# Summing four embedding rows of a token: POOL's additions from four buffers, or accumulating gathers into one

## The chip, the cores and the metric

One core of one Trainium2 chip runs the whole program. Five engines take part: PE (matmul), DVE (vector), ACT (scalar), POOL (which also issues the indirect DMAs) and SP (which issues plain DMAs). Each runs its own list of instructions in order and waits on semaphores. The metric is the time of one execution on the device, in microseconds.

## The reference

The kernel computes a small multimodal network for 16 samples (`B = 16`), float32 throughout. Each sample has 512 text tokens and 16 image patches, and a hidden width of 192. The part that matters is how a text token is embedded:

```python
word_e = word_table[word_ids]
seg_e = seg_table[seg_ids]
modal_e = modalities_table[modalities_ids]
npi_e = npi_table[npi_ids]
posi_e = posi_table[posi_ids]
age_e = _time2vec(age_tau, age_w, age_b, age_w0, age_b0)
delay_e = _time2vec(delays_tau, delay_w, delay_b, delay_w0, delay_b0)
emb = word_e + seg_e + posi_e + modal_e + delay_e + age_e + npi_e
emb = _layer_norm(emb, ln_gamma, ln_beta, LN_EPS)
```

`_time2vec` is a sine of an affine function of one number per token (and one linear column). After the embedding come a layer norm, an attention with 64 landmarks and an iterated pseudo-inverse, and a mixture of 64 experts with soft routing.

## The kernel before

The program is a row of blocks, one after the other: setup (to about 59 us), landmarks (to about 770 us), pseudo-inverse, attention, experts, combine. The change lies in the first two.

The landmark stage takes one sample in a turn, 16 turns. A sample's 512 tokens lie as four tiles of 128 partitions (`TT = 4`). Three tables and a fourth one of the 64 sums of a modality row and a segment row (`pair_dram`, made in the setup) are gathered by indirect DMAs that POOL issues: `gather_rows` (L248), 4 tiles x 4 tables = 16 gathers for a sample, each 128 rows of 768 bytes, into `got[128, 4 tiles, 4 tables, 192]`. The first sample's gathers are issued in the setup (L326), those of sample b + 1 in the landmark stage after sample b has been summed (L627 to L630).

`sum_rows` (L614) on POOL adds up a sample in four instructions: L616 adds tables 0 and 1 to tables 2 and 3 (128 x 1536), L619 adds the two halves into `emb` (128 x 768), L623 and L625 add the sines of age and delay from `whole`. L616 waits for all 16 gathers; L619 waits until DVE has read the former sample's `emb` (L920, semaphore `summed`); L623 waits for ACT's sines (L783).

DVE works on two samples in a turn: for the present one the scores and probabilities (L939, L947, L956, L964, L1019), for the next ones the angles (L892), their fractions (L906), the moments and layer norm of the embedding (L913 to L924) and the second moments, woven between. A turn's order is fixed by hand: L939 (sums of `hnT` over the landmark windows), L906, L913 to L156 (moments of `emb` of the next sample), L947 and L948 (`ql`), L920 and L924 (four instructions each, one for a tile), L956 on (`sim2` of the present sample), six rounds of L964 and L1019. PE's first part of a turn turns `hn` (L657), makes keys, queries and values (L668, L677, L690) and then `sim2` (L700) and the scores (L711). ACT copies from PSUM, and computes the exponentials (L854), the rounding of the angles (L779, which waits until the sum that reads the last sines is done) and the sines (L783).

L608 copies a sample's indices; L611 is an addition of one column that nothing reads, put ahead of the gathers, behind the wait for that copy.

Of the kernel before, what the change touches and what calls it, by code (L numbers as in the profile page):

```python
# [10 lines left out]
ALU = mybir.AluOpType  # L11
# [4 lines left out]
P = 128  # L16
# [157 lines left out]
def build(nc, t):  # L174
    with ExitStack() as ctx:
        def sb(name, shape, dt=F32, where=ctx):
            return where.enter_context(nc.sbuf_tensor(name, shape, dt))

        def sem(name):
            return ctx.enter_context(nc.semaphore(name))  # L180
# [21 lines left out]
        with ExitStack() as three:  # L202
# [3 lines left out]
            with ExitStack() as two:  # L206
# [19 lines left out]
                c.got = sb("got", [P, TT, 4, H], where=two)  # L226
                c.gathered = sem("gathered")
# [20 lines left out]
def gather_rows(gp, c, t):  # L248

    for k in range(TT):  # L250
        for r, table in enumerate(("L0_txt_word_table", "L0_txt_npi_table", "L0_txt_posi_table", None)):
            gp.indirect_dma_start(out=c.got[:, k, r, :], out_offset=None, in_=t[table] if table else c.pair_dram,
                                  in_offset=bass.IndirectOffsetOnAxis(ap=c.idx_b[:, r, k:k + 1], axis=0)
                                  ).then_inc(c.gathered, 16)


def setup(nc, c, t, sb, sem):
# [34 lines left out]
    with nc.Block() as block:  # L292
# [25 lines left out]
        def _(gp):  # L318
# [7 lines left out]
            gather_rows(gp, c, t)  # L326
# [232 lines left out]
def landmarks(nc, c, t, sb, sem):  # L559
# [30 lines left out]
    summed, paired, emb_in = sem("lm_summed"), sem("lm_paired"), sem("lm_emb_in")  # L590
# [10 lines left out]
    with nc.Block() as block:  # L601
        @block.gpsimd
        def _(gp):
            spare = sb("spare", [P, 1])

            def gathers(b):

                nc.gpsimd.tensor_copy(c.idx_b[:], c.idx[:, :, bass.ds(b * TT, TT)]).then_inc(gp_done, 1)  # L608
                gp.wait_ge(gp_done, b)

                nc.gpsimd.tensor_tensor(spare[:], c.const[:, 0:1], c.const[:, 0:1], ALU.add)  # L611
                gather_rows(gp, c, t)

            def sum_rows(b):  # L614
                gp.wait_ge(c.gathered, b * (16 * 4 * TT) + 16 * 4 * TT)
                nc.gpsimd.tensor_tensor(c.got[:, :, 0:2, :], c.got[:, :, 0:2, :], c.got[:, :, 2:4, :], ALU.add).then_inc(paired, 1)  # L616
                gp.wait_ge(paired, b + 1)
                gp.wait_ge(summed, ONE + b)
                nc.gpsimd.tensor_tensor(emb[:], c.got[:, :, 0, :], c.got[:, :, 1, :], ALU.add).then_inc(halfway, 1)  # L619

                gp.wait_ge(sined, b + 1)
                gp.wait_ge(halfway, 2 * b + 1)
                nc.gpsimd.tensor_tensor(emb[:], emb[:], whole[:, :, 0, :], ALU.add).then_inc(halfway, 1)  # L623
                gp.wait_ge(halfway, 2 * b + 2)
# [1382 lines left out]
```

## Time and profile before

| | us |
|---|---|
| median of three runs | 1978.26 |
| lowest, highest | 1957.86, 2011.49 |
| span of the profiled execution | 1963.3 |
| DVE busy in the span | 1211.6 (62%) |
| PE busy in the span | 1514.3 (77%) |
| POOL busy in the span | 593.9 (30%) |

The page gives the profiled execution's span, from its first to its last instruction, and no other time of that execution. Busy shares are means over blocks with different limits; the landmark stage has to be read by itself. Times in the rows are counted from the span's start. In a timeline, a row is: start, duration, engine, line, operation, output<-inputs, shapes, count, and in brackets the idle time before it with what ended it.

### The profile page before, as it was taken

What the parts mean: (1) busy time and instruction counts of PE and PEld (TensorE: products, weight loads), DVE (VectorE), ACT (ScalarE), POOL (GpSimd) and SP (SyncE); (2) the same over time, 40 slices, a digit from 0 to 9 for tenths busy, and PEclk for the clock granted to TensorE, in tenths of its full rate; (3) what the DMA queues carried; (4) which work ended last, traced back from release to release, by engine and by line L of the source; (5) the groups of instructions that cost most, each with busy time, mean ns of one, the idle gap of its engine ahead of it and who ended that gap; (6) DMA issues with size and microseconds to landing.
All of it is one profiled execution on the core that took longest, in us unless ns stands there. A gap on an engine that the chain in (4) does not pass through costs nothing. (4 is left out here: it accounts for less than half of the span.)

```text
span 1963.3 us, 33727 instructions
## 1 busy us (share of the span) xinstructions
PE 1514.3 (77%) x10280; PEld 1095.4 (56%) x10280; DVE 1211.6 (62%) x3530; ACT 871.2 (44%) x1786; POOL 593.9 (30%) x647
## 2 busy tenths in 40 slices
PE   5177877787878787999999878988988964545458
PEld 3155655555656565999999745545545531212235
DVE  5867788888887855666656657767677740100025
ACT  1234555555555543555545456566566641101000
POOL 3577656666565400432222021101111100000003
PEclk9578889899998898899999889999999977767765
DMA  4022211222112101000010030000000009999943
GB/s 100 25 59 75 60 59 55 66 68 59 62 53 61 47 19 35 17 16 16 16 32 16 18 112 28 25 17 25 17 28 25 17 9 257 282 286 283 282 129 138
DMA packets 49607, 146.84 MB, mean 75 GB/s; under 512 B 9301, under 2 KB 21178, under 8 KB 49466
## 3 DMA queue, kind: packets, MB, share of 16 engines
q1 hardware_dynamic: 33810, 114.58, 20.3%
q0 software_dynamic: 14592, 31.67, 6.0%
q10 hardware_dynamic: 1176, 0.25, 0.1%
q8 instruction: 12, 0.20, 0.0%
q14 instruction: 17, 0.14, 0.0%
HBM read 122.04 MB, written 24.43 MB: 75 GB/s over the span
## 5 line engine op out<-in xcount | busy, mean ns | idle before, releaser
L711 PE MATMUL psum<-lm_k,lm_ql 128*128 128x512 f32 x192 | 120.9, 716 | 71.5 <-ACT lm_p L854 71.5
L1852 PE MATMUL psum<-ex_w,ex_xg 96*32 96x256 f32 (+3 forms) x512 | 74.5, 751 | 126.6 <-DMA ex_w<-in_L_ffn_b 122.5
L1137 PE MATMUL psum<-pi_r,pi_q 128*128 128x144 f32 (+1 forms) x1152 | 152.8, 284 | 2.8 <-DVE pi_r L1189 2.7
L1155 ACT ACTIVATE pi_q<-psum 128x432 f32<-128x432 f32 x192 | 102.0, 531 | 116.0 <-PE psum L1131 116.0
L1137 PEld LDWEIGHTS psum<-pi_r,pi_q 128*128 128x128 f32 x1152 | 144.4, 191 | 7.8 <-DVE pi_r L1189 7.5
L1891 DVE COPY ex_hT<-psum 128x768 f32<-128x768 f32 x16 | 15.3, 958 | 211.2 <-PE psum L1863 211.2
L668 PE MATMUL psum<-lm_hnT,late_room 96*128 96x288 f32 (+1 forms) x384 | 121.1, 475 | 9.5 <-ACT lm_hnT L773 9.5
L1131 PE MATMUL psum<-pi_ev 128*128 128x144 f32 x960 | 124.1, 286 | 0.0
L1852 PEld LDWEIGHTS psum<-ex_w,ex_xg 96*32 96x32 f32 (+1 forms) x512 | 23.1, 154 | 176.2 <-DMA ex_w<-in_L_ffn_b 103.0
L1131 PEld LDWEIGHTS psum<-pi_ev 128*128 128x128 f32 x960 | 120.3, 190 | 0.0
L1884 ACT ACTIVATE ex_hs<-psum 128x768 f32<-128x768 f32 x16 | 13.0, 811 | 235.4 <-PE psum L1852 235.4
L668 PEld LDWEIGHTS psum<-lm_hnT,late_room 96*128 96x128 f32 x384 | 83.9, 226 | 36.4 <-ACT lm_hnT L773 14.4
L854 ACT ACTIVATE lm_p<-psum,lm_small 128x576 f32<-128x576 f32 x96 | 71.1, 741 | 69.0 <-DVE lm_small L964 68.9
L1642 DVE TENSOR_REDUCE at_neg<-psum 128x12 f32<-128x768 f32 (+1 forms) x80 | 76.0, 950 | 40.4 <-PE psum L1357 34.1
L1159 ACT ACTIVATE pi_ev<-psum 128x384 f32<-128x384 f32 x160 | 78.6, 491 | 46.8 <-PE psum L1137 46.8
L1189 DVE SCALAR_TENSOR_TENSOR pi_r<-pi_ev,pi_q 128x384 f32<-128x384 f32 x160 | 92.9, 580 | 0.0
L1532 ACT ACTIVATE at_e<-at_e 128x768 f32<-128x768 f32 (+1 forms) x80 | 67.0, 837 | 57.0 <-DVE at_e L1643 56.0
L1356 PE MATMUL psum<-at_kl,at_qb 128*128 128x512 f32 (+1 forms) x160 | 84.7, 611 | 8.8 <-DMA at_qb<-q_rows 6.1
L1085 POOL TENSOR_TENSOR pi_start<-E,pi_inv_c 64x192 f32<-64x192 f32 x56 | 34.9, 622 | 178.1 <-DVE pi_r L1189 153.0
L1366 PE MATMUL psum<-const,at_e 128*128 128x128 f32 x480 | 69.4, 281 | 23.0 <-ACT at_p1T L1527 19.3
L1527 ACT ACTIVATE at_p1T<-psum 128x256 f32<-128x256 f32 (+3 forms) x160 | 60.2, 427 | 59.0 <-PE psum L1366 58.6
L1839 POOL COPY ex_xg<-late_room 97x256 f32 x16 | 6.4, 402 | 246.2 <-PE psum L1852 217.2
(290 smaller groups left out, 3906.2 us busy)
## 6 DMA issues: line engine op xcount, KB each, us to landing
ex_w<-in_L_ffn_w SPq DMA_DIRECT2D x32, 2304.0 KB, 18.4
q_rows<-lm_q SPq DMA_DIRECT2D x16, 528.0 KB, 2.7
at_qb<-q_rows SPq DMA_DIRECT2D x16, 528.0 KB, 3.5
attn_rows<-lm_x SPq DMA_DIRECT2D x16, 384.0 KB, 2.9
pi_x_in<-attn_rows SPq DMA_DIRECT2D x32, 192.0 KB, 2.5
out<-h POOLq DMA_DIRECT2D x16, 384.0 KB, 2.9
router_rows<-at_CT SPq DMA_DIRECT2D x16, 132.0 KB, 2.3
co_CT<-router_rows SPq DMA_DIRECT2D x16, 132.0 KB, 2.5
```

The source lines that it names most:

```text
L668: last = nc.tensor.matmul(ps[:, bank(product), 0:width], c.wT[:, e, lo:lo + P], hnT[:, e, c0:c0 + width], start=(e == 0), stop=(e == 1))
L711: nc.tensor.matmul(ps[:, bank(product), 0:512], ql[:, 2 * p:2 * p + 2, :], src[:, 0:512], start=True, stop=True)
L854: nc.scalar.activation(p3[:, p % 3, :], src, ACT.Exp, bias=small[:, 3, p:p + 1], accum_out=small[:, 4, p:p + 1]).then_inc(exp3, 1)
L1131: last = nc.tensor.matmul(a[s][:, p, :], x[:, s, p, 0:HW], x[:, s, p, :], start=True, stop=True)
L1137: last = nc.tensor.matmul(bb[s][:, p, lo:EV], q[:, s, p, 0:HW], r[:, s, p, lo:EV], start=True, stop=True)
L1155: nc.scalar.activation(q[:, s], a[s], ACT.Copy).then_inc(q_in[s], 1)
L1159: nc.scalar.activation(ev[:, s, :, 0:HW], bb[s][:, :, 0:HW], ACT.Copy, scale=0.25).then_inc(e_in[s], 1)
L1189: nc.vector.scalar_tensor_tensor(r[:, s, :, 0:HW], x[:, s, :, 0:HW], 3.0, q[:, s, :, 0:HW], ALU.mult, ALU.add).then_inc(r_in[s], 1)
L1356: nc.tensor.matmul(out[0:n, 0:512], qb[:, 0, c0:c0 + n], klf[:, 0:512], start=True, stop=True)
L1366: last = nc.tensor.transpose(out[:, P * p:P * p + P], e1[:, k, HW * p:HW * p + HW], c.ident)
L1642: ch.link(nc.vector.tensor_reduce(neg[0:n, k % 2, :], src, AX.X, ALU.max, negate=True))
L1852: last = nc.tensor.matmul(hid[u][R32 * j:R32 * j + R32, c0:c0 + n], xg[0:rows, u, k, j, :], w1[u][0:rows, j, k, c0:c0 + n], start=(k == 0) ...
```

## The change

`got` holds one row per token. For each table a round of four gathers (one for each tile) is issued; the first table's gathers write, the other three add to what is there, inside the DMA. Each tile has its own semaphore, and a round begins after all four gathers of the round before have landed; behind that wait stands an instruction like L611. `sum_rows` loses its two additions over the tables; the addition of the first sines reads `got`.

```diff
-                c.got = sb("got", [P, TT, 4, H], where=two)
-                c.gathered = sem("gathered")
+                c.got = sb("got", [P, TT, H], where=two)
+                c.gathered = [sem(f"gathered_{k}") for k in range(TT)]
...
+def gather_rows(gp, nc, c, t, b, spare):
+
+    for r, table in enumerate(TABLES):
+        if r:
+            for k in range(TT):
+                gp.wait_ge(c.gathered[k], b * PER_TILE + DMA * r)
+            nc.gpsimd.tensor_tensor(spare[:, r:r + 1], c.const[:, 0:1], c.const[:, 0:1], ALU.add)
+        for k in range(TT):
+            gp.indirect_dma_start(out=c.got[:, k, :], out_offset=None, in_=t[table] if table else c.pair_dram,
+                                  in_offset=bass.IndirectOffsetOnAxis(ap=c.idx_b[:, r, k:k + 1], axis=0),
+                                  compute_op=ALU.add if r else ALU.bypass).then_inc(c.gathered[k], 16)
...
             def sum_rows(b):
-                gp.wait_ge(c.gathered, b * (16 * 4 * TT) + 16 * 4 * TT)
-                nc.gpsimd.tensor_tensor(c.got[:, :, 0:2, :], c.got[:, :, 0:2, :], c.got[:, :, 2:4, :], ALU.add).then_inc(paired, 1)
-                gp.wait_ge(paired, b + 1)
+                for k in range(TT):
+                    gp.wait_ge(c.gathered[k], b * PER_TILE + PER_TILE)
                 gp.wait_ge(summed, ONE + b)
-                nc.gpsimd.tensor_tensor(emb[:], c.got[:, :, 0, :], c.got[:, :, 1, :], ALU.add).then_inc(halfway, 1)
-
                 gp.wait_ge(sined, b + 1)
-                gp.wait_ge(halfway, 2 * b + 1)
-                nc.gpsimd.tensor_tensor(emb[:], emb[:], whole[:, :, 0, :], ALU.add).then_inc(halfway, 1)
-                gp.wait_ge(halfway, 2 * b + 2)
+                nc.gpsimd.tensor_tensor(emb[:], c.got[:], whole[:, :, 0, :], ALU.add).then_inc(halfway, 1)
+                gp.wait_ge(halfway, b + 1)
                 nc.gpsimd.tensor_tensor(emb[:], emb[:], whole[:, :, 1, :], ALU.add).then_inc(emb_in, 1)
                 gp.wait_ge(emb_in, ONE + b + 1)
```

On POOL, in the loop over the samples of the landmark stage, the sums and the start of the next sample's gathers stand so before (the row of four gathers repeats three times more):

```order
L616 TENSOR_TENSOR got<-got 128x4x384 [waits gathered]
L617 REGISTER_ALU
L619 TENSOR_TENSOR lm_emb<-got 128x768 [waits lm_summed,lm_paired]
L622 ISA [waits lm_sined]
L623 TENSOR_TENSOR lm_emb<-lm_emb,lm_whole 128x768 [waits lm_halfway]
L625 TENSOR_TENSOR lm_emb<-lm_emb,lm_whole 128x768 [waits lm_halfway]
L608 COPY idx_b<-idx 128x16
L611 TENSOR_TENSOR lm_spare<-const 128x1 [waits lm_gp]
L252 DMA got<-in_L_txt_word_table,idx_b 128x192
L252 DMA got<-in_L_txt_npi_table,idx_b 128x192
L252 DMA got<-in_L_txt_posi_table,idx_b 128x192
L252 DMA got<-modal_seg_table,idx_b 128x192
```

In the same place of the same loop they now stand so:

```order
L627 TENSOR_TENSOR lm_emb<-got,lm_whole 128x768 [waits lm_sined,lm_summed]
L629 TENSOR_TENSOR lm_emb<-lm_emb,lm_whole 128x768 [waits lm_halfway]
L616 COPY idx_b<-idx 128x16
L619 TENSOR_TENSOR lm_spare<-const 128x1 [waits lm_gp]
L260 DMA got<-in_L_txt_word_table,idx_b 128x192 x4
L258 TENSOR_TENSOR lm_spare<-const 128x1 [waits gathered_2,gathered_3,gathered_1,gathered_0]
L260 DMA got<-in_L_txt_npi_table,idx_b 128x192 x4
L258 TENSOR_TENSOR lm_spare<-const 128x1 [waits gathered_2,gathered_3,gathered_1,gathered_0]
L260 DMA got<-in_L_txt_posi_table,idx_b 128x192 x4
L258 TENSOR_TENSOR lm_spare<-const 128x1 [waits gathered_2,gathered_3,gathered_1,gathered_0]
L260 DMA got<-modal_seg_table,idx_b 128x192 x4
```

The two additions over the tables are gone, the first addition of sines waits for `summed` and `sined` at once, and the gathers go table by table, with a wait for the landing of the round before at three places.

In the setup block POOL issued the first sample's gathers without a wait among them (4 of the 16):

```order
L323 COPY idx_b<-idx 128x16 [waits setup_dve]
L252 DMA got<-in_L_txt_word_table,idx_b 128x192 [waits setup_pairs_stored,setup_first_idx]
L252 DMA got<-in_L_txt_npi_table,idx_b 128x192
L252 DMA got<-in_L_txt_posi_table,idx_b 128x192
L252 DMA got<-modal_seg_table,idx_b 128x192
```

Now the same three waits stand among them, still inside the setup block:

```order
L331 COPY idx_b<-idx 128x16 [waits setup_dve]
L260 DMA got<-in_L_txt_word_table,idx_b 128x192 [waits setup_pairs_stored,setup_first_idx]
L258 TENSOR_TENSOR spare<-const 128x1 [waits gathered_2,gathered_3,gathered_1,gathered_0]
L260 DMA got<-in_L_txt_npi_table,idx_b 128x192 x4
L260 DMA got<-in_L_txt_posi_table,idx_b 128x192 x4
L260 DMA got<-modal_seg_table,idx_b 128x192 x4
```

The block ends on POOL only when the last round has been issued, so three landings now lie ahead of that end.

## Rows read from the trace of the kernel before

**Rows 1.** Head of the profile's page: the profiled execution's span.

```profile
span 1963.3 us, 33727 instructions
```

**Rows 2.** Busy times of stretches: length, each engine's busy us, granted clock, DMA.

```profile
407.40:424.40 17.00, 14.66 (x80) 11.79 (x80) 16.20 (x36) 8.37 (x15) 8.12 (x5) 1.00 0.08 32
407.40:448.20 40.80, 32.50 (x215) 24.03 (x215) 35.43 (x92) 22.92 (x51) 25.37 (x23) 0.92 0.21 61
609.60:627.70 18.10, 18.10 (x73) 14.83 (x74) 12.54 (x35) 7.67 (x15) 5.21 (x3) 0.68 0.07 30
609.60:650.90 41.30, 35.61 (x214) 26.39 (x214) 31.48 (x92) 22.59 (x51) 20.69 (x20) 0.86 0.17 51
```

**Rows 3.** Timeline of POOL, from one sample's L616 to the next one's.

```profile
406.30 3.44 POOL L616 TENSOR_TENSOR got<-got 128x1536 f32<-128x1536 f32 x1 [1.68 <-DMA got<-modal_seg_table,idx_b]
418.23 1.98 POOL L619 TENSOR_TENSOR lm_emb<-got 128x768 f32<-128x768 f32 x1 [8.48 <-DVE lm_hm L920]
...
424.41 0.19 POOL L611 TENSOR_TENSOR lm_spare<-const 128x1 f32<-128x1 f32 x1
...
443.98 0.95 POOL L252 DMA_INDIRECT got<-modal_seg_table,idx_b  x1 [0.31 <-issue]
446.65 3.43 POOL L616 TENSOR_TENSOR got<-got 128x1536 f32<-128x1536 f32 x1 [1.72 <-DMA got<-modal_seg_table,idx_b]
```

**Rows 4.** Timeline of DVE and PE in the same turn.

```profile
408.69 2.67 DVE L906 SCALAR_TENSOR_TENSOR lm_turns<-lm_whole,lm_turns 128x1536 f32<-128x1536 f32 x1
...
418.12 6.06 DVE L924 SCALAR_TENSOR_TENSOR lm_hm<-lm_hm,lm_rstd,late_room 128x192 f32<-128x192 f32 x4
...
418.35 1.55 PE L700 MATMUL psum<-lm_land,lm_ql 128*128 128x64 f32 x12
...
424.31 0.56 DVE L956 TENSOR_REDUCE lm_small<-psum 128x6 f32<-128x384 f32 x1
```

**Rows 5.** DVE's L924 and L906: ns (least/median/greatest), first and last start.

```profile
L924 DVE SCALAR_TENSOR_TENSOR lm_hm<-lm_hm,lm_rstd,late_room x64: 405/1187/2022, 84.9 to 702.5; 128x192 f32<-128x192 f32 x64
...
L906 DVE SCALAR_TENSOR_TENSOR lm_turns<-lm_whole,lm_turns x16: 1743/1981/3091, 68.7 to 652.2; 128x1536 f32<-128x1536 f32 x16
```

**Rows 6.** Timelines of POOL, DVE and ACT, start of the landmark stage.

```profile
59.65 7.43 DVE L892 SCALAR_TENSOR_TENSOR lm_turns<-late_room 128x192 f32<-128x192 f32 x8 [3.75 <-PEq L292]
...
59.87 3.48 POOL L616 TENSOR_TENSOR got<-got 128x1536 f32<-128x1536 f32 x1 [12.50 <-POOLq L292]
...
72.15 4.91 POOL L623 TENSOR_TENSOR lm_emb<-lm_emb,lm_whole 128x768 f32<-128x768 f32 x1 [6.92 <-ACT lm_whole L783]
...
93.94 2.72 DVE L892 SCALAR_TENSOR_TENSOR lm_turns<-late_room 128x192 f32<-128x192 f32 x8 [1.61 <-ACT lm_whole L783]
...
111.72 1.48 ACT L779 ACTIVATE lm_whole<-lm_turns 128x1536 f32<-128x1536 f32 x1 [1.19 <-POOL lm_emb L625]
...
113.23 1.76 DVE L906 SCALAR_TENSOR_TENSOR lm_turns<-lm_whole,lm_turns 128x1536 f32<-128x1536 f32 x1 [15.31 <-ACT lm_whole L779]
```

**Rows 7.** Timeline of DVE: two small instructions that were held.

```profile
136.21 2.87 DVE L156 SCALAR_TENSOR_TENSOR lm_rstd<-lm_rt,lm_rstd 128x4 f32<-128x4 f32 x1
...
370.14 3.38 DVE L154 SCALAR_TENSOR_TENSOR lm_rt<-lm_rt,lm_ve 128x4 f32<-128x4 f32 x1
```

**Rows 8.** POOL's DMA issues by line, ns (least/median/greatest).

```profile
L252 POOL DMA_INDIRECT got<-in_L_txt_npi_table,idx_b x64: 945/949/1938, 28.9 to 650.5; - x64
...
L1934 POOL DMA_DIRECT2D out<-h x16: 788/788/949, 1903.5 to 1957.1; - x16
...
L1936 POOL DMA_DIRECT2D out<-h_img x16: 526/526/564, 1904.4 to 1957.9; - x16
```

**Rows 9.** Timeline of DVE in the turn at 609.6.

```profile
627.81 0.56 DVE L956 TENSOR_REDUCE lm_small<-psum 128x6 f32<-128x384 f32 x1 [4.82 <-PE psum L700]
```

**Rows 10.** Timelines: POOL's last sum, and DVE's first use of it.

```profile
668.02 1.80 POOL L625 TENSOR_TENSOR lm_emb<-lm_emb,lm_whole 128x768 f32<-128x768 f32 x1
...
694.76 0.15 DVE L913 TENSOR_TENSOR lm_emb<-lm_emb,late_room 128x4 f32<-128x4 f32 x1
```

More of the change, by code:

```diff
@@ L245, in build @@
             combine(nc, c, t, lambda n, s, d=F32: sb("co_" + n, s, d, work), sem)
[L248 to L254, printed above, removed]
+TABLES = ("L0_txt_word_table", "L0_txt_npi_table", "L0_txt_posi_table", None)
+PER_TILE = DMA * len(TABLES)
+def gather_rows(gp, nc, c, t, b, spare):
[8 more added lines that the diff above has]
+                                  compute_op=ALU.add if r else ALU.bypass).then_inc(c.gathered[k], 16)
 def setup(nc, c, t, sb, sem):
@@ L325, in _ @@
             gp.wait_ge(pairs_stored, 16)
-            gather_rows(gp, c, t)
+            gather_rows(gp, nc, c, t, 0, sb("spare", [P, len(TABLES)]))
         @block.tensor
@@ L589, in landmarks @@
     cleared = sem("lm_cleared")
[L590 removed]
+    summed, emb_in = sem("lm_summed"), sem("lm_emb_in")
     turned, rounded, reduced, sined = sem("lm_turned"), sem("lm_rounded"), sem("lm_reduced"), sem("lm_sined")
@@ L603, in _ @@
         def _(gp):
-            spare = sb("spare", [P, 1])
+            spare = sb("spare", [P, len(TABLES)])
             def gathers(b):
@@ L609, in gathers @@
                 gp.wait_ge(gp_done, b)
-                nc.gpsimd.tensor_tensor(spare[:], c.const[:, 0:1], c.const[:, 0:1], ALU.add)
-                gather_rows(gp, c, t)
+                nc.gpsimd.tensor_tensor(spare[:, 0:1], c.const[:, 0:1], c.const[:, 0:1], ALU.add)
+                gather_rows(gp, nc, c, t, b, spare)
             def sum_rows(b):
-                gp.wait_ge(c.gathered, b * (16 * 4 * TT) + 16 * 4 * TT)
-                nc.gpsimd.tensor_tensor(c.got[:, :, 0:2, :], c.got[:, :, 0:2, :], c.got[:, :, 2:4, :], ALU.add).then_inc(paired, 1)
-                gp.wait_ge(paired, b + 1)
+                for k in range(TT):
+                    gp.wait_ge(c.gathered[k], b * PER_TILE + PER_TILE)
                 gp.wait_ge(summed, ONE + b)
-                nc.gpsimd.tensor_tensor(emb[:], c.got[:, :, 0, :], c.got[:, :, 1, :], ALU.add).then_inc(halfway, 1)
                 gp.wait_ge(sined, b + 1)
-                gp.wait_ge(halfway, 2 * b + 1)
-                nc.gpsimd.tensor_tensor(emb[:], emb[:], whole[:, :, 0, :], ALU.add).then_inc(halfway, 1)
-                gp.wait_ge(halfway, 2 * b + 2)
+                nc.gpsimd.tensor_tensor(emb[:], c.got[:], whole[:, :, 0, :], ALU.add).then_inc(halfway, 1)
+                gp.wait_ge(halfway, b + 1)
                 nc.gpsimd.tensor_tensor(emb[:], emb[:], whole[:, :, 1, :], ALU.add).then_inc(emb_in, 1)
```

## The prediction

> **What bounds the kernel now.** I read the views from the whole to the one stage that the change touches. The profiled execution spans 1963.3 us [rows 1]; that is 15.0 us (0.8%) below the median of the three runs, 1978.26, so the sum below is made against the span and carried over to the median as a difference. The gathers and their additions belong to the landmark stage, about 60 to 770 us, one turn per image. The busy table of one ordinary turn [rows 2] shows 40.8 us, of which DVE is busy 35.4, PE 32.5 and POOL 25.4. POOL waits: its addition L619 starts after 8.48 us of idleness, released by DVE's L920 [rows 3]. So POOL is not late in an ordinary turn, and shortening its work is worth nothing by that fact alone.
>
> What POOL's additions cost shows on DVE. L924 is four instructions that take 0.41 us each when alone (minimum 405 ns, [rows 5]); in the ordinary turn the four take 6.06 us, 418.12 to 424.18 [rows 4], precisely while L619, L623 and L625 run (from 418.23, and over shortly before the 424.41 of L611, [rows 3]). Three additions, three L924 held for some 1.96 us instead of 0.41, which is 1.55 us each. L906, 1.74 us alone [rows 5], takes 2.67 us [rows 4] where L616 (406.30 to 409.74, [rows 3]) overlaps it. DVE starts L956 right after, at 424.31 and without any wait, although its input, PE's L700, has been there since 419.90 [rows 4]: DVE is the late one, by 4.4 us. A POOL addition that reads SBUF thus stops DVE, and DVE sets the turn.
>
> **Part 1, removed: L616 and L619, 16 each.** Per image they are worth what they hold DVE up:
> - At the start, while the first L616 and L619 run, eight L892 take 7.43 us where eight take 2.72 later [rows 6]: 4.7 us. They feed the sine chain, and the first L623 stands 6.92 us until its end [rows 6], so it is path.
> - Turns 0 and 1: L616 holds one small instruction, as L156 with 2.87 us where 0.16 is usual [rows 7], and L619 another for 0.9: 3.6 us each, 7.2 together. PE and ACT alternate with DVE there, so it is path.
> - Four turns (those beginning at 200, 241, 365 and 651 us): one small instruction is held for the whole of L616, as L154 with 3.38 us [rows 7], 3.2 us over its usual time; with one L924 (1.55) that is 4.8 each, 19 together.
> - Eight turns: L906 is held by 0.5 to 1.35 us, 0.9 in the mean, and one L924 by 1.55: 2.45 each, 19.6 together.
>
> Gross: 4.7 + 7.2 + 19 + 19.6 = 50.5 us. L623 and L625 stay (as L627 and L629), so two of the three L924 stalls stay. An ordinary turn would go from 40.8 to 38.3 us. There is room for it, and for the 4.8 of the four turns nearly: the 4.4 us by which L700 is older.
>
> **Part 2, added: three rounds of waiting.** The 16 gathers stay 16, at a pitch of 0.95 + 0.31 us [rows 3, 8]. Between rounds POOL now waits for the landing, 1.72 us after the last issue [rows 3], then runs one spare instruction: from L611's start to the first gather is about 0.45 us (424.41 against fifteen pitches back from 443.98, and one issue that was 0.28 longer). Instead of the usual 0.31 a round boundary costs 1.72 + 0.45 = 2.15, so 1.85 more, three times: 5.5 us. Removed are 3.43 + 1.98 = 5.4 us [rows 3]. POOL's loop, from L619's start at 418.23 to the end of the next L616 at 450.08, was 31.9 us and stays about 32. The new waits hold back only POOL's own queue: the later gathers, the copy of the next indices, and the two sine additions. In an ordinary turn of 38.3 us six us of idleness remain, and the sum is needed only long after it is made (the last one is ready at 669.82 and first used at 694.76, 25 us, [rows 10]). So in ordinary turns I cost it at nothing; that cover is the loop's slack.
>
> The first image's gathers have cover too: POOL idles 12.50 us between them and the first L616 at 59.87 [rows 6], against 5.5 us of new waiting and 3.8 of Part 3. After that it is different: the first sum is done at 78.9 (72.15 + 4.91 and an L625), the second releases ACT's L779 at 111.72, and DVE stands still for 15.31 us until that has come [rows 6]. There, and in the next turn, POOL's loop is path.
>
> **Part 3, unknown: what an accumulating gather costs.** No row shows one. Issue: a plain one takes 0.949 us [rows 8]. Lower bound 0 more; a stored tile of 512 row pieces takes 0.788 us and one of 16 takes 0.526 [rows 8], 0.5 ns for a piece, so a second list of 128 pieces is 0.07 us; upper bound a whole second issue, 0.95 us. I take 0.1, nearer to the POOL rows that show the price of a piece. Landing: 0 to 1.72 us more (a second trip, to read what is there); a gain is excluded, since the same row is still fetched. I take the middle, 0.85. For a start-up turn that is 12 x 0.1 + 3 x 0.85 + 0.1 = 3.9 us, two turns, 7.7 us lost. The Trainium skill, "DMA: Bandwidth & Descriptors", section "Anatomy of one DMA", gives a DMA issued by POOL about 2.0 us plus its bytes over 436 GB/s, 2.2 us for a 96 KB gather; no run here shows an accumulating one, and by that price in place of 1.72 the two start-up turns would lose 3 us instead of the 5 of the landing term.
>
> **Part 4, the clock.** In the turn at 609.6 us only one L924 was held (POOL waited for the sines), so DVE arrived early; but it then waited 4.82 us for PE's L700 [rows 9]. PE had the lower level in most of the first 18.1 us (granted 0.68 in the mean, against 1.00 in the ordinary turn's first 17.0), and the turn took 41.3 us, no less than the others [rows 2]. When PE's first part is slow, DVE's early arrival is worth nothing, and the turn even exceeds 40.8. Of the fourteen turns from 200 us on, three begin so. What a shorter turn does to it I can't derive; I take four of twelve turns, each losing some 2.5 us of gain and 1 us more: 14 us.
>
> **Sum.** 50.5 - 7.7 - 14 = 29 us. Span 1934, median 1978 - 29 = 1949.
>
> **Rivals.**
> 1. The whole gain stays (little extra landing, few slow starts): 42 to 50 us, 1932 at the middle. For it: nothing says that the slow starts become more frequent. Against it: the turn at 609.6. Chance 0.25.
> 2. No gain: PE's slow starts, or the two remaining additions moved onto instructions that matter more, eat it; between 10 us less and 15 more, about 1973. For it: PE's and DVE's busy times in a turn are close, 32.5 and 35.4 [rows 2]. Chance 0.15. It also covers that less is removed than the words say: two of POOL's four additions remain.
> 3. Slower: POOL's loop becomes the turn. Its place is the twelve accumulating issues. At 0.95 us more each and 0.85 us more for each of three landings the loop is 32 + 11.4 + 2.6 = 46.0 us; fifteen loops from the first sum (78.9 - 4.7 = 74.2) end at 764, 69 us after the point where DVE takes the last sum now (694.76, [rows 10]): 2047. The loop decides from (694.76 - 74.2) / 15 = 41.4 us on, that is from 0.57 us more per accumulating issue; 2% slower needs 44.0 us, 0.78 more. Against it: the price of a piece [rows 8]. For it: the untried kind of DMA. Chance 0.15. The Trainium skill, "Collectives: The Full Stack", section "The bandwidth ceiling", says that an addition made by the DMA takes two source reads and so two read descriptors per chunk; no run here shows it, and if POOL's issue doubled by it, this rival's time is what follows.
>
> My forecast has 0.45.
>
> **How the numbers follow.** Forecast 1949, with its own range 1938 to 1965. The range reaches to the gross gain and the scatter of a run (the lowest of three is 20 us under the median) below, 1915, and above to a POOL loop that has begun to decide, 2000; what is left out is most of rival 3 and the odd run. 2%, about what a measurement of this kernel can tell from no change, is 39.6 us: below 1938.7 is rival 1 with an edge of the forecast, 0.28; over 2017.8 most of rival 3, 0.13; between lies 0.59.
>
> **What would show it.** In the profile of the changed kernel: L616 and L619's kind gone, two of four L924's instances near 1.96 us and the others at 0.41; L906 at 1.74; eight first L892 near 2.7; turns near 38 us; POOL still waiting for DVE before its first addition. An accumulating issue well over 1.1 us, a landing wait over 2.6 us, or POOL's first addition released by a gather in ordinary turns would make Part 3 wrong; L956 waiting for L700 in more than four turns, or in none, Part 4.

## The result, and the profile of the changed kernel

The change makes the kernel slower. Its median is 2013.22 us (4 runs, 2005.70 to 2016.83) against 1984.51 us (4 runs, 1957.86 to 2011.49) of the kernel before beside it: ratio 1.022, 95% interval 1.016 to 1.028, some 43 us of the 1968 that the kernel before took in later runs. The ratio compares fast runs alone, so it is not the quotient of these two medians. The whole interval lies above 1; whether the loss is over 2% it leaves open. The prediction was 1949 us, and its third rival, slower because POOL's loop becomes the turn, is what came, at less than the 2047 us that it gave.

Line numbers shift. The additions L616 and L619 are gone, L623 and L625 became L627 (adds the first sine) and L629 (the second). The gathers are L260, the spare instruction after a landing L258. DVE's L892, L906, L924, L939, L956 are now L896, L910, L928, L943, L960, PE's L700 is L704, and ACT's L779 (the rounding) and L783 (the sine) are L783 and L787.

The head of the page and the busy time of two stretches of an ordinary loop (columns: stretch, its length, busy us and instructions of PE, weight loads, DVE, ACT, POOL, granted clock, DMA share, GB/s), which answer to [rows 1, 2]:

```profile
span 2011.3 us, 33857 instructions
```

```profile
428.80:472.40 43.60, 33.85 (x159) 25.22 (x163) 27.95 (x89) 20.87 (x48) 28.89 (x23) 0.80 0.32 58
428.80:446.00 17.20, 11.69 (x40) 9.04 (x41) 9.20 (x34) 5.04 (x11) 12.32 (x11) 0.60 0.16 25
```

The span grew by 48.0 us. DVE's work became less, 27.95 us where a turn had 35.43, as the prediction wanted, and yet the turn takes 43.6 instead of 40.8. No engine is busy for even 80% of it, and PE, granted 0.60 of full speed in the mean of the first 17.2 us, has part of that at the lower of its two levels. So the time must be in waits, and the loop that has them is POOL's. Its timeline from one sum to the next (start, duration, engine, line, operation; in brackets the idle time ahead and what ended it), which answers to [rows 3]:

```profile
428.80 1.80 POOL L627 TENSOR_TENSOR lm_emb<-got,lm_whole 128x768 f32<-128x768 f32 x1 [2.16 <-DMA got<-modal_seg_table,idx_b]
430.68 1.80 POOL L629 TENSOR_TENSOR lm_emb<-lm_emb,lm_whole 128x768 f32<-128x768 f32 x1
...
437.26 2.77 POOL L260 DMA_INDIRECT got<-in_L_txt_word_table,idx_b  x1 [0.30 <-issue]
442.59 0.19 POOL L258 TENSOR_TENSOR lm_spare<-const 128x1 f32<-128x1 f32 x1 [2.56 <-DMA got<-in_L_txt_word_table,idx_b]
443.26 1.58 POOL L260 DMA_INDIRECT got<-in_L_txt_npi_table,idx_b  x1 [0.47 <-issue]
...
452.57 0.19 POOL L258 TENSOR_TENSOR lm_spare<-const 128x1 f32<-128x1 f32 x1 [2.17 <-DMA got<-in_L_txt_npi_table,idx_b]
...
472.43 1.83 POOL L627 TENSOR_TENSOR lm_emb<-got,lm_whole 128x768 f32<-128x768 f32 x1 [2.16 <-DMA got<-modal_seg_table,idx_b]
```

No wait here is for another engine: POOL adds, issues, waits for its own transfers, and begins again after 43.63 us (472.43 - 428.80). PE's lower clock therefore cannot be what sets this loop. (One gather, at 437.26, takes 2.77 us; the last section comes back to it.) Before, the first addition that waited was released by DVE [rows 3]; now a gather ends POOL's last wait. The issue of one gather, by table (ns, least/median/greatest), answers to [rows 8]:

```profile
L260 POOL DMA_INDIRECT got<-in_L_txt_word_table,idx_b x64: 942/970/3530, 27.8 to 702.2; - x64
L260 POOL DMA_INDIRECT got<-in_L_txt_npi_table,idx_b x64: 1540/1570/1804, 36.9 to 713.7; - x64
...
L260 POOL DMA_INDIRECT got<-modal_seg_table,idx_b x64: 1549/1551/1678, 56.7 to 735.5; - x64
```

The word rows are still gathered plainly, 0.95 to 0.97 us; the others accumulate, 1.55 us. That is 0.60 us more for each of twelve, 7.2 us per loop.

How POOL's lateness reaches the others is seen on ACT and DVE. First ACT's wait in total (us, times, longest), then rows of the timelines of DVE, ACT and POOL: the first turn, an ordinary one, and the end of the stage:

```profile
ACT lm_whole L783 <- POOL lm_emb L629: 76.9, 14, 11.9
```

```profile
125.11 1.76 DVE L910 SCALAR_TENSOR_TENSOR lm_turns<-lm_whole,lm_turns 128x1536 f32<-128x1536 f32 x1 [25.04 <-ACT lm_whole L783]
...
432.51 1.48 ACT L783 ACTIVATE lm_whole<-lm_turns 128x1536 f32<-128x1536 f32 x1 [5.12 <-POOL lm_emb L629]
...
479.85 1.35 DVE L943 TENSOR_REDUCE lm_hnl<-lm_hnT 96x128 f32<-96x1152 f32 x1 [3.01 <-ACT lm_hnT L777]
...
741.22 1.81 POOL L629 TENSOR_TENSOR lm_emb<-lm_emb,lm_whole 128x768 f32<-128x768 f32 x1
...
743.06 0.17 DVE L917 TENSOR_TENSOR lm_emb<-lm_emb,late_room 128x4 f32<-128x4 f32 x1 [0.25 <-POOL lm_emb L629]
```

ACT's L783 overwrites the sines that POOL's L629 reads, so it stands until L629 is over (430.68 + 1.80 = 432.48; L783 starts at 432.51). Behind it in ACT's queue are the copies of `lm_hnT`, for which DVE's next turn waits. Before, ACT waited for that sum once, 1.2 us; now fourteen times, 76.9 us. At the end of the stage nothing is left of the 25 us by which the last sum was early [rows 10]: L629 ends at 743.03 and DVE uses it at 743.06. The first turn, which was short of cover already [rows 6], has DVE standing for 25.04 us instead of 15.31.

What was hoped for did come. DVE's L928 and L910 (ns, least/median/greatest), which answer to [rows 5], are held by nothing any more:

```profile
L928 DVE SCALAR_TENSOR_TENSOR lm_hm<-lm_hm,lm_rstd,late_room x64: 404/412/454, 87.1 to 750.8; 128x192 f32<-128x192 f32 x64
```

```profile
L910 DVE SCALAR_TENSOR_TENSOR lm_turns<-lm_whole,lm_turns x16: 1743/1744/1759, 71.0 to 702.3; 128x1536 f32<-128x1536 f32 x16
```

Where the 48.0 us of span lie: the first turn begins 2.1 us later (98.72, from 96.58); the first two turns take 71.51 + 43.52 instead of 56.51 + 46.95, 11.6 more; the next eleven take 44.30 instead of 40.99 in the mean, 36.4 more; the rest is 2.1 less. (A turn is counted from one start of DVE's L939, now L943, to the next.)

### The profile page after: what moved, and what is told of

The parts are those of the page before. It is cut to its first block and busy times, and to the rows that moved or that the text cites. A ratio compares the mean times of both kernels' runs of the same rounds, so it can differ in the third digit from the quotient of the medians.

```text
span 2011.3 us, 33857 instructions
## 1 busy us (share of the span) xinstructions
PE 1542.8 (77%) x10280; PEld 1115.5 (55%) x10280; DVE 1122.0 (56%) x3530; ACT 867.4 (43%) x1786; POOL 645.2 (32%) x663
## 3 DMA queue, kind: packets, MB, share of 16 engines
q1 hardware_dynamic: 33810, 114.58, 19.8%
q0 software_dynamic: 33024, 31.67, 9.8%
## 5 line engine op out<-in xcount | busy, mean ns | idle before, releaser
L672 PE MATMUL psum<-lm_hnT,late_room 96*128 96x288 f32 (+1 forms) x384 | 150.4, 564 | 65.9 <-ACT lm_hnT L777 65.9
L672 PEld LDWEIGHTS psum<-lm_hnT,late_room 96*128 96x128 f32 x384 | 101.7, 274 | 102.0 <-ACT lm_hnT L777 70.6
L715 PE MATMUL psum<-lm_k,lm_ql 128*128 128x512 f32 x192 | 106.1, 635 | 39.3 <-ACT lm_p L858 39.3
L260 POOL DMA_INDIRECT got<-in_L_txt_npi_table,idx_b x64 | 101.4, 1585 | 21.9 <-issue 21.9
L260 POOL DMA_INDIRECT got<-in_L_txt_posi_table,idx_b x64 | 99.9, 1561 | 21.8 <-issue 21.8
L260 POOL DMA_INDIRECT got<-modal_seg_table,idx_b x64 | 99.7, 1558 | 20.5 <-issue 20.5
L260 POOL DMA_INDIRECT got<-in_L_txt_word_table,idx_b x64 | 87.7, 1370 | 22.2 <-issue 19.6
```

Of the source, the lines that this page charges most:

```text
L260: gp.indirect_dma_start(out=c.got[:, k, :], out_offset=None, in_=t[table] if table else c.pair_dram, in_offset=bass.IndirectOffsetOnAxis(a ...
L672: last = nc.tensor.matmul(ps[:, bank(product), 0:width], c.wT[:, e, lo:lo + P], hnT[:, e, c0:c0 + width], start=(e == 0), stop=(e == 1))
L715: nc.tensor.matmul(ps[:, bank(product), 0:512], ql[:, 2 * p:2 * p + 2, :], src[:, 0:512], start=True, stop=True)
```

## The experiments

Two theories were on trial. T: POOL's loop is the turn, made so by the price of the accumulating issue together with the landing waits. P: what the removed additions were worth depends on where POOL's additions fall on DVE. The rivals are in the texts on record. All ratios are to the kernel before, run beside it on the same chip. Kernels that are not called complete leave tables out of the sum. "Mean turn" is worked out from each trace as above, over the same eleven turns, and "released" says what ended most of POOL's wait ahead of the additions.

| kernel | mean turn, us | released by | ratio (95%) |
|---|---|---|---|
| before | 40.99 | DVE, 12 times | 1 |
| after | 44.30 | landing, 15 | 1.022 (1.016 to 1.028) |
| e1, plain rounds | 39.89 | landing 10, sines 6 | 0.978 (0.970 to 0.986) |
| e2, eight accumulate | 42.14 | landing, 15 | 1.007 (1.002 to 1.011) |
| e3 / e12, half rounds | 39.17 (e3) | landing, 14 | 0.987 (0.977 to 0.998) / 0.984 (0.979 to 0.988) |
| e4, two additions dropped | 37.19 | sines, 14 | 0.965 (0.958 to 0.972) |
| e5, three additions later | 40.78 | DVE, 12 | 0.995 (0.991 to 0.999) |
| e6, four additions later | 39.06 | DVE, 11 | 0.999 (0.995 to 1.004) |
| e7, setup alone accumulates | 39.53 | landing 11, sines 5 | 0.983 (0.969 to 0.997) |
| e8, two fillers per gather | 40.89 | landing, 14 | 0.995 (0.990 to 1.000) |
| e9, four fillers per gather | 42.51 | landing, 15 | 1.007 (1.003 to 1.012) |
| e10, pairs, gated | 39.65 | DVE, 11 | 0.988 (0.981 to 0.995) |
| e11, pairs | 40.01 | DVE, 10 | 0.990 (0.986 to 0.993) |

### e1: the same rounds and waits, plain gathers

```diff
-                                  compute_op=ALU.add if r else ALU.bypass).then_inc(c.gathered[k], 16)
+                                  compute_op=ALU.bypass).then_inc(c.gathered[k], 16)
```

> The changed kernel with its three round waits and its spare instructions, but every gather writes and none adds, so that the sum of the tables is left out (the last table alone remains). Theory T (POOL's loop is the turn, and it grew by the price of the accumulating gathers: twelve issues of 1.55 us where 0.95 is plain, three landing waits of 2.15 where 1.72): the loop falls from 43.7 us by 7.2 + 1.3 to about 35, the ordinary turn to 38 to 39.5 us and is DVE's or PE's again, POOL waits for DVE's L924 line ahead of its first addition, and the time is 1935 to 1955, ratio to the kernel before 0.970 to 0.985. Rival W (the three waits for a landing are what costs, whatever the gathers do): turns stay at 42 us or more, ratio 1.01 to 1.02. Rival C (PE's lower clock, 0.839 in the mean where it was 0.862, is what costs): ratio about 1.02, turns of 43 to 44 us with POOL idle in them.

Measured: 1929.20 us, ratio 0.978. Everything is as in the changed kernel but the operation of twelve gathers (each overwrites what lies there, so the sum lacks three tables), and 0.044 of the ratio, 87 us (of the 1968.19 that before took there), is gone. By the two intervals that is 87 +- 20. The issue falls back to 0.95 us, and the additions wait for ACT's sines in six samples, so POOL is no longer always last. T stands; the rounds of waiting alone do not make the loss. It is not all won, though: six of the eleven turns take over 40.5 us, which the section on the prediction takes up.

### e2: eight accumulate

The last round writes instead of adding, so three tables are left out of the sum.

```diff
+                                  compute_op=ALU.add if r in (1, 2) else ALU.bypass).then_inc(c.gathered[k], 16)
```

> The changed kernel with the last of its three adding rounds made a plain one (the sum over the tables is left out), so that eight gathers accumulate and not twelve. Theory T, as a dose: POOL's loop is 43.7 - 4 x 0.60 - 0.43 = 40.9 us, the ordinary turn is 40.9 us and set by POOL, hardly other than the 41.0 of the kernel before; the start-up still loses some 8 to 12 us, ratio 1.00 to 1.01. Rival W: turns as in the changed kernel, 43.7, ratio 1.02. Rival C: no relation of the turn to the number of accumulating gathers.

Measured: 1980.58 us, ratio 1.007, between e1 and the changed kernel, with a loop of 42.0 us, 1.1 more than expected. The two prices stand side by side in one trace (ns, least/median/greatest):

```profile
L260 POOL DMA_INDIRECT got<-in_L_txt_posi_table,idx_b x64: 1540/1549/1776, 47.0 to 684.7; - x64
L260 POOL DMA_INDIRECT got<-modal_seg_table,idx_b x64: 946/963/1355, 56.9 to 693.6; - x64
```

Same shape, same queue, same turn: the accumulating one 1.55, the plain one 0.96. Which table is read does not matter, since modal's price follows the operation.

### e3 and e12: all twelve accumulate, waits per half round

Two tiles wait for their own predecessors, two gathers back, instead of all four for the whole round; the kernel is complete.

```diff
         for k in range(TT):
+            if r and k % 2 == 0:
+                gp.wait_ge(c.gathered[k], b * PER_TILE + DMA * r)
+                gp.wait_ge(c.gathered[k + 1], b * PER_TILE + DMA * r)
```

> The changed kernel, whole and summing all four tables, but a round waits in halves: ahead of the gathers of tiles 0 and 1 only those two tiles' former gathers are waited for, then those of tiles 2 and 3, so that a landing is hidden behind two issues. Six spare instructions and not three, twelve accumulating issues as before. Theory T: the landing waits vanish but for the last one; the loop is 3.9 + 0.45 + 4 x 1.25 + 12 x 1.85 + 6 x 0.65 + 2.15 = 37.6 us, the ordinary turn 38.5 to 40 us, the setup no longer waits for POOL; 1950 to 1975, ratio 0.98 to 0.995. Rival W agrees here (the waits are gone). Rival C: ratio 1.02. If the price of accumulating lies in the DMA engines and not in POOL's issue, the waits come back in full.

> The kernel with waits per half round a second time, complete, in more rounds, beside the two kernels with pairs: whether a version with all twelve accumulating gathers beats the kernel before. Its first comparison gave 0.987 with an interval from 0.977 to 0.998; the same again is expected, 0.98 to 0.995, loop 38.3 us.

Measured: 1945.51 us, ratio 0.987, and again 1934.82 us, ratio 0.984 (0.979 to 0.988). POOL's timeline shows where the waits went:

```profile
416.85 0.19 POOL L260 TENSOR_TENSOR lm_spare<-const 128x1 f32<-128x1 f32 x1 [1.93 <-DMA got<-in_L_txt_word_table,idx_b]
417.51 1.58 POOL L261 DMA_INDIRECT got<-in_L_txt_npi_table,idx_b  x1 [0.47 <-issue]
...
420.39 0.79 POOL L260 TENSOR_TENSOR lm_spare<-const 128x1 f32<-128x1 f32 x1
421.33 1.56 POOL L261 DMA_INDIRECT got<-in_L_txt_npi_table,idx_b  x1 [0.16 <-issue]
...
443.61 1.81 POOL L628 TENSOR_TENSOR lm_emb<-got,lm_whole 128x768 f32<-128x768 f32 x1 [2.35 <-DMA got<-modal_seg_table,idx_b]
```

In this loop only the wait after the word rows and the last one remain (1.93 and 2.35 us); between, the two gathers that follow cover the landing. The loop is 38.4 us (405.19 to 443.61) at the same 1.55 us per issue. So the accumulating issue alone does not lose either: **price and waits together carry the loop over the turn.** POOL is still the last to be ready in e3, but 38.4 us is less than the 41.0 of the former turn. This version beats both kernels.

### e4: the removed additions alone

Before's sixteen gathers, without L616 and L619 and without three of the four tables in the sum.

```diff
-                nc.gpsimd.tensor_tensor(c.got[:, :, 0:2, :], c.got[:, :, 0:2, :], c.got[:, :, 2:4, :], ALU.add).then_inc(paired, 1)
-                nc.gpsimd.tensor_tensor(emb[:], c.got[:, :, 0, :], c.got[:, :, 1, :], ALU.add).then_inc(halfway, 1)
-                nc.gpsimd.tensor_tensor(emb[:], emb[:], whole[:, :, 0, :], ALU.add).then_inc(halfway, 1)
+                nc.gpsimd.tensor_tensor(emb[:], c.got[:, :, 0, :], whole[:, :, 0, :], ALU.add).then_inc(halfway, 1)
```

> The kernel before with its sixteen plain gathers in a row, without POOL's two additions over the tables (tables two to four are left out of the sum). This is the removal alone. The prediction's Part 1: DVE loses 50 us of stalls, less what slow starts of PE take back (14), and the start-up loops of POOL are 5.4 us shorter, twice: 1935 to 1950, ratio 0.970 to 0.983, ordinary turns 38 to 39.5 us. Rival: the stalls were no path, and the time stays, ratio 0.995 to 1.005.

Measured: 1900.54 us, ratio 0.965, a larger gain than expected: 69 +- 14 us. The trace says why. POOL's first addition now waits for the sines (us, times, longest), and so it begins when the second pass over the hidden rows (L924 before, L919 here) is all but over:

```profile
POOL lm_emb L618 <- ACT lm_whole L778: 161.4, 14, 18.7
```

```profile
486.66 1.41 DVE L919 SCALAR_TENSOR_TENSOR lm_hm<-lm_hm,lm_rstd,late_room 128x192 f32<-128x192 f32 x4
...
487.90 1.83 POOL L618 TENSOR_TENSOR lm_emb<-got,lm_whole 128x768 f32<-128x768 f32 x1 [10.89 <-ACT lm_whole L778]
```

The prediction had left two L924 stalls in place. But with L616 gone DVE reaches the pass earlier against ACT's sines: it ends at 488.07, when the first remaining addition has just begun. All 64 of these instructions take 0.41 to 0.42 us.

### e5 and e6: the four additions kept, and moved behind L924

In e5 the wait that let L619 start moves from the end of L920 to the end of L924; in e6 it also stands ahead of L616. Both are complete.

```diff
-                gp.wait_ge(summed, ONE + b)
+                gp.wait_ge(embedded, ONE + b)
```

> The kernel before, complete, with one wait changed: POOL's last three additions (L619, L623, L625) wait until VectorE's second pass over the hidden rows (L924) has ended, where they waited until its first pass (L920) had ended; L616 stays where it was. Theory P (the additions cost VectorE time only where they fall on L924 and L906, and nothing where they fall on the PSUM and small work behind L924): L924 takes 1.4 instead of 6.1 us for its four, the 0.9 us on L906 stay, ordinary turns 36.0 to 37.5 instead of 40.8, ratio 0.970 to 0.980 to the kernel before. Rival Q (the additions slow whatever VectorE does beside them, so that moving them only moves the loss, and the kernel without the two additions gained by having two fewer): turns 39.5 to 41, ratio 0.99 to 1.00.

> The kernel before, complete, with all four of POOL's additions waiting until VectorE's L924 has ended (L616 too). Theory P: both L906 (2.1 to 2.2 us) and L924 (1.4 us) run undisturbed; POOL's loop from addition to addition is L616 3.4 + three additions 5.7 + sixteen gathers of 1.25 us = 20 + about 3 for the landing, 32 to 33 us, below the turn of 35.7, so the turns come to 35.7 to 36.5 and the ratio to 0.962 to 0.973, like the kernel that left two additions out. Rival Q: 0.985 to 1.00. Rival L (the loop, now chained to L924, is longer than the turn): turns 37 to 39 with POOL never idle, ratio 0.975 to 0.985.

Measured: 0.995 and 0.999. L924 is free in an ordinary turn of both (1.41 us for four), as P said, but most of the gain does not come. Rows of DVE and PE in one turn of e5, then the busy table of its first 17 us (columns as above):

```profile
409.61 3.40 DVE L154 SCALAR_TENSOR_TENSOR lm_rt<-lm_rt,lm_ve 128x4 f32<-128x4 f32 x1
...
415.86 1.41 DVE L924 SCALAR_TENSOR_TENSOR lm_hm<-lm_hm,lm_rstd,late_room 128x192 f32<-128x192 f32 x4
...
420.19 1.55 PE L700 MATMUL psum<-lm_land,lm_ql 128*128 128x64 f32 x12
...
421.78 0.56 DVE L956 TENSOR_REDUCE lm_small<-psum 128x6 f32<-128x384 f32 x1 [4.51 <-PE psum L700]
```

```profile
402.72:419.72 17.00, 17.00 (x58) 13.82 (x59) 13.89 (x35) 5.73 (x11) 9.70 (x5) 0.61 0.16 51
```

The 3.4 us of L616 now meet a small instruction (L154, otherwise 0.16) and hold it for their whole length. In this turn that costs nothing, though: PE is busy without a gap, granted 0.61, and DVE waits 4.51 us for it afterwards. Seven of e5's eleven turns are of this kind (granted 0.61 to 0.66 in the first 17 us, L956 waiting 3.8 to 4.7 us for PE, 41.3 to 42.8 us long), against two in the kernel before; the other four, granted 1.00, take 38.7 us. So slow starts of PE, the effect of the prediction's Part 4, take back much of e5's gain. What makes them more frequent is not shown. DVE's timeline of e6:

```profile
404.06 1.41 DVE L924 SCALAR_TENSOR_TENSOR lm_hm<-lm_hm,lm_rstd,late_room 128x192 f32<-128x192 f32 x4
406.80 0.56 DVE L956 TENSOR_REDUCE lm_small<-psum 128x6 f32<-128x384 f32 x1 [1.34 <-PE psum L700]
...
411.61 1.17 DVE L148 TENSOR_SCALAR lm_rt<-lm_ve 128x4 int32<-128x4 int32 x1
...
413.59 1.46 DVE L1013 TENSOR_TENSOR lm_x<-lm_w,lm_small 64x384 f32<-64x384 f32 x1
```

In e6 three small ones (L536, L148, L1013) are held by 0.3 to 1.0 us each, 2.2 us together; L1013 takes 0.55 undisturbed. Here PE is not late, and the turn is 37.9 us where six of e4's eleven take 35.7: the loss is moved and only partly removed. So the ratios are those of rival Q of the texts on record, and its mechanism shows in e6; e5 does not decide between Q and P. e6's profiled execution spans 1936.1 us, well below its median of 1962.76, so its mean turn flatters it.

The Trainium skill, "SBUF — State Buffer", section "Who interferes with whom", says that a DVE instruction with two inputs in SBUF contends with a GpSimd instruction that reads SBUF, and that one with at most one such input (outside some faster modes) does not. This case agrees for the large ones: L924 with two, 0.41 us alone and 1.96 beside an addition [rows 5]; L956 reads PSUM and takes 0.56 beside e6's first addition. Two small ones with one SBUF input, L148 and L536, were held in e6 all the same (1.17 and 0.49 us against 0.17); in which mode they ran no run shows.

### e7: what the setup costs

Accumulating gathers in the setup, plain ones in every later sample (where three tables are left out of the sum).

```diff
+            gather_rows(gp, nc, c, t, 0, sb("spare", [P, len(TABLES)]), ALU.add)
```

> The changed kernel with accumulating gathers in the setup alone and plain ones (the sum over the tables is left out) in every later token group. It isolates what the change costs at the start. Theory T (the loop of POOL in the ordinary turns makes nearly all of the loss): the ordinary turns as in the kernel with plain rounds throughout (36 to 42 us), the first VectorE pass about 66.5 us instead of about 60 to 62, one start-up turn longer; 5 to 15 us above the plain kernel's 1929, so 1934 to 1945, ratio 0.980 to 0.988 to the kernel before. Rival U (the start sets the phase for all turns, so that the setup alone brings the loss): ratio 1.01 to 1.02.

Measured: 1941.29 us, ratio 0.983, as T had it. The intervals of e1 and e7 overlap, so the time alone does not show the setup's price; the traces do: DVE's first L896 starts at 66.45 us, in e1 at 60.05.

### e8 and e9: POOL made longer without accumulating

One-element additions behind each of the twelve later gathers, which are plain, so that three tables are left out of the sum: two additions in e8, four in e9.

```diff
+            if r:
+                for f in range(2):
+                    at = len(TABLES) + ((r - 1) * TT + k) * 2 + f
+                    nc.gpsimd.tensor_tensor(spare[:, at:at + 1], c.const[:, 0:1], c.const[:, 0:1], ALU.add)
```

> The changed kernel with plain gathers (the sum over the tables is left out) and behind each of the twelve gathers of the last three rounds two additions of one element per partition on POOL, which read nothing that is waited for: about 0.55 to 0.75 us more per gather, as much as an accumulating one takes longer, with the transfers as they were. Theory T (POOL's time in the loop is what the turn lengthens by): POOL's loop 42.5 to 45 us, ordinary turns the same, ratio 1.005 to 1.03 to the kernel before. Rival R (the accumulating transfers themselves, their reads and packets, slow the turn, not POOL's issue time): turns 36 to 42 as with plain rounds, ratio 0.975 to 0.985.

Measured: ratio 0.995. The filler was cheaper than intended: the gathers follow each other in 1.48 us instead of 1.25, so the dose was 0.23 and not 0.60. It fell between T's range and R's, and could not tell them apart. Hence the second:

> As the filler kernel before it, with four one-element additions behind each of the twelve later gathers where there were two; two turned out to lengthen a gather's place in the loop by 0.23 us only (1.25 to 1.48), against the 0.60 of an accumulating one. Gathers stay plain (the sum over the tables is left out). Four should make it 1.78 to 1.9, close to an accumulating gather's 1.85. Theory T (POOL's time is what counts, however it is spent): loop 42 to 44 us, ordinary turns the same, ratio 1.005 to 1.03. Rival R (the accumulating transfers themselves slow the turn): turns 37 to 41, ratio 0.975 to 1.00.

Measured: 1982.32 us, ratio 1.007. Two gathers of its timeline:

```profile
432.36 0.97 POOL L260 DMA_INDIRECT got<-in_L_txt_posi_table,idx_b  x1 [0.15 <-issue]
433.35 0.62 POOL L266 TENSOR_TENSOR lm_spare<-const 128x1 f32<-128x1 f32 x4
434.12 0.97 POOL L260 DMA_INDIRECT got<-in_L_txt_posi_table,idx_b  x1
```

The pitch is 1.76 us here, 0.51 more than plain, with plain transfers. Loop (41.9 us in the median) and ratio equal those of e2, 42.0 us and 1.007, where eight gathers accumulate. So it is POOL's time that makes the turn; the accumulating transfers themselves need not be charged with anything, beyond their longer landing.

### e10 and e11: pairs

Two buffers per tile, eight accumulating gathers (npi onto word, modal onto posi), whose landing waits lie under the plain gathers between, and one addition more than in the changed kernel. In e10 the additions also wait for the second pass, as in e5. Both are complete.

```diff
+TABLES = (("L0_txt_word_table", 0), ("L0_txt_posi_table", 2), ("L0_txt_npi_table", 1), (None, 3))
+        if r >= 2:
+            for k in range(TT):
+                gp.wait_ge(c.gathered[s * TT + k], b * PER_TILE + DMA)
```

> Complete. Two buffers per token tile: word and posi rows are gathered plainly, npi accumulates onto word and modal onto posi (eight accumulating gathers, whose landing waits lie under the four plain gathers between), one POOL addition joins the two buffers, and POOL's three additions wait until VectorE's L924 of the kernel before (L928 here) has ended. POOL's loop by the measured parts: additions 6 + index copy 0.7 + 8 x 1.25 + 8 x 1.85 + two spares 1.3 + landing 2.2 = 35 us, just below the turn. Theory T and P together: no 3.4 us addition on VectorE's work and no loss on L928, turns 36 to 38.5, ratio 0.970 to 0.985. Rival: moved additions catch the small VectorE operations as in the kernels with moved additions, turns 38 to 41, ratio 0.99 to 1.00.

> Complete. The same pairs, with POOL's additions behind the first pass over the hidden rows, as in the kernel before. Loop 35 us as above. Theory P (the three additions on the second pass cost 4.7 us of VectorE per turn): if the loop is shorter than the turn, the additions fall on the second pass again, turns 39.5 to 41, ratio 0.985 to 0.998; if POOL comes last (loop as long as the turn), they fall behind it and the turns are 36 to 38.5, ratio 0.970 to 0.985.

Measured: 0.988 and 0.990. POOL waits for DVE again (49.2 us in 11 samples, 60.7 in 10), so the loop is shorter than the turn, and in e11 the second pass is held again, up to 2.08 us per instruction. Neither is told apart from e3 with certainty. e10 missed its expected range: its ordinary turns are 36.2 to 36.3 us where PE is granted 1.00 in their first 17 us, and 41.4 to 43.3 where it is granted 0.55 to 0.66 and DVE waits 6.4 to 8.1 us for PE. A slow PE phase takes back what DVE gives.

## Why the prediction missed

**The step that failed is Part 3's issue term.** It took 0.1 us per accumulating issue, "nearer to the POOL rows that show the price of a piece"; the chip takes 0.60. The bounds, 0 to 0.95, held it; the choice inside them went by direct stores, whose price per piece says nothing of an accumulating gather. Rival 3 named the mechanism and the place, and put its turning point at 0.57 us. Two of the three signs that were to make Part 3 wrong came: an issue well over 1.1 us, and POOL's first addition released by a gather.

Its landing term was over-sized per landing, 0.85 against about 0.44 (2.16 now, 1.72 in [rows 3]). Against that, **Part 2's "about 32" us of loop was too short,** so POOL had less room than it seemed. By the rows of 428.80 to 472.43 the loop is 31.8 (the prediction's parts) + 7.2 (issue) + 1.4 (three landings) + 0.8 (the word rows, which land after 2.56 and not 1.72) + 0.6 (0.67 and not 0.45 from a spare to the next gather, three times) + 1.8 (one gather held at 2.77), 43.6. With 0.1 us per issue instead of 0.60 the same loop is 37.6, under the 41.4 from which rival 3 decides. Without the last three terms, 3.2 us, it would be 40.4, under it too. So the missing 0.5 us decided, and it needed the small terms behind it.

**Part 2's cover** was read from the wrong consumer. The prediction named DVE's use of the sum, 25 us late; the first to need POOL's last addition to be over is ACT's next rounding (L779, now L783), which overwrites what that addition reads, and behind which the copies of `lm_hnT` stand. An ordinary turn of the kernel before, POOL and ACT:

```profile
422.17 1.80 POOL L625 TENSOR_TENSOR lm_emb<-lm_emb,lm_whole 128x768 f32<-128x768 f32 x1
...
443.78 1.47 ACT L779 ACTIVATE lm_whole<-lm_turns 128x1536 f32<-128x1536 f32 x1
```

That cover is 19.8 us, and it is made in the first turns: behind the second sum it is 0.03 us, behind the fourth 15.4, as POOL's loops there take 33 us and the turns more. In the changed kernel the loop takes 42.3 us from the first on, the cover stays at 0.03 us from the second sum on, and ACT waits 76.9 us. In e1 it is back, 11.7 to 16.6 us from the fifth sum on.

**The setup** was counted as hidden under 12.50 us of idleness at a price of 5.5 + 3.8 us. POOL's last setup gather ends at 63.83 (62.28 + 1.55) where before it ended at 47.37 (59.87 - 12.50): 16.5 us more, and DVE's first sine stage starts at 66.69, 7.0 later than in [rows 6]:

```profile
62.28 1.55 POOL L260 DMA_INDIRECT got<-modal_seg_table,idx_b  x1 [0.30 <-issue]
...
66.69 2.72 DVE L896 SCALAR_TENSOR_TENSOR lm_turns<-late_room 128x192 f32<-128x192 f32 x8 [10.59 <-PEq L300]
```

The eight L896 take 2.72 us, 4.7 less, as Part 1 said for this place; the start that is 7.0 us later eats more than that.

**Part 1 was right in kind and short in size.** Its 50.5 us gross assumed that two L924 stalls stay; e4 measures 69 +- 14 net of slow PE starts. All the stalls went, and the start gained more too: in e4's trace the third turn begins 18.5 us earlier, where Part 1 had 11.9. In the changed kernel the stalls went as well, without profit.

**Part 4** named the right effect and undersized it: it took a third of the turns at 3.5 us. In e1 six of eleven turns are over 40.5 us, while the quick ones take 35.7 to 37.8. The first 17 us of a turn of 42.12 us and of one of 36.67 (columns as above), and DVE's wait for PE in each:

```profile
427.10:444.10 17.00, 17.00 (x59) 13.81 (x60) 10.56 (x35) 5.84 (x11) 7.73 (x7) 0.61 0.23 72
469.22:486.22 17.00, 16.15 (x88) 12.81 (x89) 14.87 (x49) 9.73 (x18) 11.59 (x9) 1.00 0.21 68
```

```profile
446.05 0.56 DVE L960 TENSOR_REDUCE lm_small<-psum 128x6 f32<-128x384 f32 x1 [7.09 <-PE psum L704]
...
481.74 0.56 DVE L960 TENSOR_REDUCE lm_small<-psum 128x6 f32<-128x384 f32 x1 [1.34 <-PE psum L704]
```

All six long turns are granted 0.60 to 0.66 there and have DVE wait 6.4 to 7.4 us; all five quick turns are granted 1.00 and wait 1.2 to 1.3. Why a turn starts slow is not shown.

In sum, with the ratios as parts of 1968 us:

| term | predicted | measured |
|---|---|---|
| two additions less, net of the slow starts (e4) | -36.5 | -69 +- 14 |
| rounds instead of gathers in a row (e1 less e4) | 0 | +25 +- 22 |
| accumulating (changed kernel less e1) | +7.7 | +87 +- 20 |
| total | -29 | +43 |

The middle row also has the order of the gathers in it, which was not separated. Most of it is not waiting but Part 4's effect: by an estimate from the two traces, e1's six long turns against e4's two make 24 of the 30 us by which its eleven turns are longer. The quick turns differ by 0.5 us (36.74 and 36.25 in the mean), so that Part 2's "nothing" for an ordinary turn is nearly right for waits without the price of accumulating.

## What to carry to other kernels

Before moving an addition into a transfer, compare the issuing engine's whole loop (issues, landing waits, held issues, everything it does) with the turn, and find who first needs it to be over: a reader whose data is overwritten counts as much as one that waits for the result. An accumulating gather costs its issuer 0.6 us more here and forces it to wait for each landing; give each wait something to hide behind, as e3 does, since with either cost alone the loop stayed under the former turn, and with both it did not. Moving a stall that two engines share gained 0 to 0.5% here: in e6 other instructions were held at the new place, and in e5 the wait for PE took the gain. So look at what will be late once the stall is gone.

## What the hardware showed that was not expected

- An accumulating indirect gather of 128 rows takes POOL 1.55 us to issue, a plain one 0.95, whichever table is read. The landing wait behind the last issue is 2.16 us against 1.72 in [rows 3]; within e2's trace it is 2.17 behind an accumulating round and 1.99 behind the plain one, in the median, so only part of the difference is the addition's.
- The queue of POOL's DMAs moves the same bytes in 2.3 times the packets (queue, kind: packets, MB, share of 16 engines), first the changed kernel, then e1, then the last stretch of the kernel before (1880 to 1964 us), where the queue has nothing but the stores of the output:

```profile
q0 software_dynamic: 33024, 31.67, 9.8%
```

```profile
q0 software_dynamic: 14592, 31.67, 6.4%
```

```profile
q0 software_dynamic: 2304, 6.49, 19.3%
```

  Without the stores, a plain gather is 48 packets ((14592 - 2304) / 256), an accumulating one 144 ((33024 - 2304 - 64 x 48) / 192); e10, with 128 accumulating gathers, has 26880, which is 128 x 144 + 128 x 48 + 2304. The Trainium skill, "Collectives: The Full Stack", section "The bandwidth ceiling", says that a reduction by the DMA takes two source reads and so two read descriptors per chunk. The packets agree with the direction, at 3 times for one gather; POOL's issue time grows by 1.6 times and does not double, so that the 2047 us which the prediction hung on a doubled issue were not reached. What POOL does in the 0.60 us is not shown by any run.
- In the landmark stage of the changed kernel 14 gathers of word rows are held, 1.9 to 3.5 us instead of 0.95 (the one of 437.26 above, 2.77). The profile names no releaser. Beside each of them runs DVE's L910, and the gather ends 0.8 us after it, here 440.03 against 439.20:

```profile
437.46 1.74 DVE L910 SCALAR_TENSOR_TENSOR lm_turns<-lm_whole,lm_turns 128x1536 f32<-128x1536 f32 x1
```

  The five gathers that are held so in the kernel before stand beside L906 in the same way. That L910 holds them is likely by this; no run takes it away. As POOL's loop sets the turn, the two meet at the same place in nearly every turn.
